# A graph layer's edge pass, sum passes and last pass: first sum pass cut to the first class, rows stored from SyncE, dense result in blocks of twenty columns

**Profiler page.** How to read it: one execution, slowest core, us unless ns; L and a number is a source line. 1 busy time by engine, 2 the same in 40 slices (tenths; PEclk the granted TensorE clock), 3 DMA queues, 4 the chain that set the end, 5 groups by cost and what they waited for, 6 DMA issues and landing times. The chain is left out here.

```text
span 3955.6 us, 70841 instructions
## 1 busy us (share of the span) xinstructions
PE 2082.8 (53%) x10111; PEld 1254.5 (32%) x10111; DVE 2810.3 (71%) x12909; ACT 1992.3 (50%) x4945; POOL 2529.7 (64%) x2627
## 2 busy tenths in 40 slices
PE   7996554777777757777677675343333111111000
PEld 5774442444444423344445442111111000000000
DVE  8999999788788757877877787454555555555443
ACT  7998884566565535555555553555443212112332
POOL 5666662555555567777777774676666676666555
PEclk9999997999999967877877876555555555555555
DMA  3213442555555545555555553787555222222221
GB/s 113 90 23 86 107 106 65 157 167 159 163 161 161 160 107 120 119 114 117 119 115 117 119 116 66 183 203 185 152 149 138 56 53 55 54 54 58 60 54 42
DMA packets 775244, 439.41 MB, mean 111 GB/s; under 512 B 546657, under 2 KB 654120, under 8 KB 775085
## 3 DMA queue, kind: packets, MB, share of 16 engines
q1 hardware_dynamic: 505364, 237.54, 23.2%
q0 software_dynamic: 82944, 84.52, 10.6%
q10 hardware_dynamic: 186902, 117.03, 10.3%
HBM read 261.53 MB, written 179.97 MB: 112 GB/s over the span
## 5 line engine op out<-in xcount | busy, mean ns | idle before, releaser
L937 POOL DMA_INDIRECT rec<-rec_sb,pos x392 | 389.1, 993 | 327.2 <-issue 316.6
L1715 POOL DMA_INDIRECT out_x<-res_L,to_L x392 | 387.9, 990 | 242.0 <-ACT res_L L1744 139.1
L1078 POOL DMA_INDIRECT nd_M<-nd,at_M x400 | 395.9, 990 | 143.5 <-issue 122.8
L1083 POOL DMA_INDIRECT pair_M<-x_ext,at_M x400 | 378.4, 946 | 122.0 <-issue 122.0
L855 PE MATMUL gps<-table,hiT 125*128 125x400 bf16 x1568 | 339.3, 365 | 180.1 <-DVE picked L789 179.0
L1535 ACT ACTIVATE node_H<-node_H,mean,M2n 125x64 f32<-125x64 f32 x800 | 275.9, 427 | 282.5 <-issue 203.4
L1105 PE MATMUL back_M<-ident,sums_M 128*128 128x128 f32 x784 | 232.9, 390 | 169.6 <-issue 169.6
L766 DVE SCALAR_TENSOR_TENSOR eq<-srcbc,recs,mask 128x128 bf16<-128x128 f32 (+3 forms) x392 | 196.0, 553 | 137.8 <-DMA srcbc<-src_rows 137.6
L1601 PE MATMUL zT_H<-ident,z_H 128*64 128x128 f32 x416 | 126.3, 407 | 317.2 <-issue 238.7
L1738 ACT ACTIVATE std_L<-M_L,coef 128x2 f32<-128x2 f32 x196 | 56.8, 290 | 458.2 <-DVE M_L L1828 458.2
L1855 PE MATMUL zT_L<-ident,z_L 128*64 128x128 f32 x200 | 60.7, 407 | 417.6 <-issue 304.7
(11 more groups left out here) (301 smaller groups left out, 7145.7 us busy)
## 6 DMA issues: line engine op xcount, KB each, us to landing
tab<-far_sum_M ACTq DMA_DIRECT2D x196, 256.0 KB
hibc_f<-dst_hi_rows SPq DMA_DIRECT2D x98, 256.0 KB
hibc<-hi_rows SPq DMA_DIRECT2D x98, 256.0 KB, 3.3
srcbc<-src_rows SPq DMA_DIRECT2D x98, 256.0 KB, 4.2
x_ext<-wide SPq DMA_DIRECT2D x100, 231.0 KB
wide<-in_x SPq DMA_DIRECT2D x100, 224.0 KB
chunk_M<-in_x SPq DMA_DIRECT2D x100, 224.0 KB
node_H<-in_x ACTq DMA_DIRECT2D x100, 224.0 KB
```

The costliest lines, as they stand in the source:

```text
L937: pool.indirect_dma_start(out=d.rec, out_offset=bass.IndirectOffsetOnAxis(ap=pos[:, s, j:j + 1], axis=0), in_=rec[:, s, j, :], in_offset=N ...
L1078: pool.indirect_dma_start(out=nd[:, s, j, :], out_offset=None, in_=d.nd, in_offset=bass.IndirectOffsetOnAxis(ap=at[:, s, j, 0:1], axis=0), ...
L1083: pool.indirect_dma_start(out=pair[:, s, j, C:C + EXT], out_offset=None, in_=d.x_ext, in_offset=bass.IndirectOffsetOnAxis(ap=at[:, s, j, 1 ...
L1715: pool.indirect_dma_start(out=d.out, out_offset=bass.IndirectOffsetOnAxis(ap=to[:, s, j:j + 1], axis=0), in_=res[:, s, j, :], in_offset=No ...
```

**Starting point.**

| what | value |
|---|---|
| time, median of 3 runs | 3959.15 us (3955.93 to 3962.03) |
| the profiled execution | 3957.34 us, span 3955.6 us |
| DVE, GpSimd (POOL) busy | 2810.3 us (71%), 2529.7 us (64%) |
| PE, ACT busy | 2082.8 us (53%), 1992.3 us (50%) |
| start of H5, of H2, of the last pass | 2481.0, 2951.4, 3054.0 us |
| DMA in 2482 to 2800, 2952 to 3050, 3060 to 3480 us | 194, 155, 54 GB/s |

**Task.**

```python
x = layernorm(x + segment_max(relu(concat(x[tgt], x[src] - x[tgt]) @ W + b), tgt))     # first layer
norm = deg_inv_sqrt[row] * deg_inv_sqrt[col]
coeffs = softmax(W2 @ relu(W1 @ [mean of x, statistics] + b1) + b2)                  # six numbers
result = coeffs[0] * x; tx = x
for k in range(1, 6):
    tx = segment_sum(norm[:, None] * tx[col], row, num_segments=N)
    result = result + coeffs[k] * tx
x = layernorm(x + result)                                                           # second layer
```

**Change tried.** H5 runs over the 9 rounds of the first class alone. What it did for the other 16 rounds is done in the last pass: the last pass's gather brings rows of 192 values in place of 128 (the table `tab1` holds the far sum from below, the far sum and the row), ScalarE scales the third part (`near_part`) and VectorE adds it (`add_near`). The tables are laid out anew: `own` holds far sum and row and takes the place of `x1`, H5 gathers 128 values in place of 64, and the last pass loads both own parts with one DMA. In the edge pass SyncE stores the rows to three tables, four turns behind its loads, in one queue with them; ScalarE issues no stores, and makes the rows three turns behind in place of two. The dense result goes by 20 columns in place of 8, and its 40 blocks are divided 8, 8, 12 and 12 among the sum passes (160, 160, 240 and 240 columns). In the rounds without gathers of the last pass, ScalarE takes the four deviations first and the copies of the targets, which wait for earlier scatters, after them.

```diff
 REC_W = 17
 EXT = C + 2
 KN = 8
-NCH = NC // KN
+KD = 20
+NCH = NC // KD
 ROUNDS = 49
-TAIL_W = (NPOS + P - ROUNDS * 1024) * 2 * C // P
+TAIL_W = (NPOS + P - ROUNDS * 1024) * 3 * C // P
 SPLIT = (0, 112, NP)
...
-    d.x1 = dram("x1", [NPOS + P, C], FP32)
-    d.tab = [dram(f"tab{t}", [NPOS + P, 2 * C], FP32) for t in range(2)]
+
+    d.tab = [dram("tab0", [NPOS + P, 2 * C], FP32), dram("tab1", [NPOS + P, 3 * C], FP32)]
+    d.own = dram("own", [NPOS + P, 2 * C], FP32)
...
-            sum_pass(nc, d, k, "H5", 5, gather=d.x1, chunks=(0, 52))
-            sum_pass(nc, d, k, "H4", 4, gather=d.tab[0], store=d.tab[1][:, C:2 * C], chunks=(52, 68))
-            sum_pass(nc, d, k, "H3", 3, gather=d.tab[1], store=d.tab[0][:, C:2 * C], chunks=(68, 84))
-            sum_pass(nc, d, k, "H2", 2, gather=d.tab[0], store=d.tab[1][:, C:2 * C], chunks=(84, NCH))
+            sum_pass(nc, d, k, "H5", 5, gather=d.own, chunks=(0, 8))
+            sum_pass(nc, d, k, "H4", 4, gather=d.tab[0], store=d.tab[1][:, 0:C], chunks=(8, 16))
+            sum_pass(nc, d, k, "H3", 3, gather=d.tab[1], store=d.tab[0][:, 0:C], chunks=(16, 28))
+            sum_pass(nc, d, k, "H2", 2, gather=d.tab[0], store=d.tab[1][:, 0:C], chunks=(28, NCH))
             last_pass(nc, d, k)
...
-        row = sb("row", [P, NS, GT, C])
-        far_sum = sb("far_sum", [P, NS, GT, 2 * C])
+        given = sb("given", [P, NS, GT, 3 * C])
+        row, far_sum = given[:, :, :, 2 * C:3 * C], given[:, :, :, C:2 * C]
...
-            with sp.Fori(0, NI) as i:
-                for s in range(NS):
-                    load(i, s)
+            def give(i, s):
+                again, = settle(sp, k, i + 1)
+                sp.wait_ge(far_back[s], again)
+                sp.wait_ge(row_ready[s], again)
+                sp.dma_start(records(d.tab[1], i, s), given[:, s]).then_inc(row_away[s], 16)
+                sp.dma_start(records(d.tab[0], i, s), given[:, s, :, 0:2 * C]).then_inc(row_away[s], 16)
+                sp.dma_start(records(d.own, i, s), given[:, s, :, C:3 * C]).then_inc(row_away[s], 16)
+
+            turns(sp, NI - 1, NS, (0, load), (4, give))
+            give(NI - 1, 0)
+            give(NI - 1, 1)
+            for s in range(NS):
+                groups = NI if s < 2 else NI - 1
+                sp.wait_ge(row_away[s], groups * 48)
...
             def give_sums(i, s):
                 act.wait_ge(u_done[s], i + 1)
-                act.wait_ge(sum_away[s], i * 32)
-                act.activation(far_sum[:, s, :, 0:C], back[s % 2][:, :, 0:C], ACT.Copy).then_inc(far_back[s], 1)
-                act.wait_ge(far_back[s], i + 1)
-                for t in d.tab:
-                    act.dma_start(records(t, i, s), far_sum[:, s]).then_inc(sum_away[s], 16)
+                act.wait_ge(row_away[s], i * 48)
+                act.activation(far_sum[:, s], back[s % 2][:, :, 0:C], ACT.Copy).then_inc(far_back[s], 1)
...
                 n, b = two_on(i, s)
                 act.wait_ge(shift_done[b], n + 1)
                 act.wait_ge(row_summed[s], i)
-                act.wait_ge(row_away[s], i * 16)
+                act.activation(ends[:, s], k.ends[:, tiles(i, s)], ACT.Copy)
                 for j in range(GT):
                     last = act.activation(row[:, s, j], u[:, s, j], ACT.Identity, scale=rstd[:, b, GT + j:GT + j + 1],
                                           bias=shift[:, b, GT + j:GT + j + 1])
                 last.then_inc(row_ready[s], 1)
-                act.wait_ge(row_ready[s], i + 1)
-                act.dma_start(records(d.x1, i, s), row[:, s]).then_inc(row_away[s], 16)
             act.wait_ge(begun, 1)
-            turns(act, NI - 1, NS, (1, source), (1, far), (0, turned), (1, pair_turned), (2, give_sums), (0, deviation),
-                  (2, make_rows))
-            for s in range(NS):
-                groups = NI if s < 2 else NI - 1
-                act.wait_ge(sum_away[s], groups * 32)
-                act.wait_ge(row_away[s], groups * 16)
+            turns(act, NI - 1, NS, (1, source), (1, far), (0, turned), (1, pair_turned), (3, make_rows), (2, give_sums),
+                  (0, deviation))
+            make_rows(NI - 1, 1)
...
                 for j in range(GT):
                     dve.bn_stats(st[:, s, j], rows[:, s, j, 0:C])
                 dve.wait_ge(small[s], i * SMALL + 1)
-                dve.tensor_copy(k.ends[:, tiles(i, s)], ends[:, s])
                 dve.scalar_tensor_tensor(k.to[:, tiles(i, s)], goes_on[:, s], FAR, rows[:, s, :, C + 1], ALU.mult, ALU.add)
...
         z = sb("z", [P, NS, HT, C])
         sums = sb("sums", [C, NS, HPOS])
         back = sb("back", [P, NS, HT, C])
-        node = sb("node", [NP, NS, KN, C])
+        node = sb("node", [NP, NS, KD, C])
...
         leaves = 16 * len(stores)
         block = scope.enter_context(nc.Block())
         def rounds(eng):
...
-            return eng.value_load(k.rounds[0:1, column:column + 1], min_val=2, max_val=ROUNDS)
+            return eng.value_load(k.rounds[0:1, 0:1], min_val=2, max_val=ROUNDS)
         def rounds_more(eng):
-            column = 3 if first else 1
-            return eng.value_load(k.rounds[0:1, column:column + 1], min_val=1, max_val=ROUNDS - 1)
+            return eng.value_load(k.rounds[0:1, 1:2], min_val=1, max_val=ROUNDS - 1)
         @block.gpsimd
...
             c0, c1 = chunks
             def columns(i, s):
-                return ds(i * (NS * KN) + (s + c0) * KN, KN)
+                return ds(i * (NS * KD) + (s + c0) * KD, KD)
             def load(i, s):
...
             def load(i, s):
                 before, = settle(sp, k, i)
                 sp.wait_ge(back_ready[s], before)
-                sp.dma_start(own[:, s], position_rows(d.tab[0][:, 0:C], i, s)).then_inc(own_in[s], 16)
+                sp.dma_start(own[:, s], position_rows(d.tab[0][:, C:2 * C], i, s)).then_inc(own_in[s], 16)
             def give(i, s):
...
             return [[sem(f"{nm}{s}_L") for s in range(NS)] for nm in names]
         at, to = sb("at", [P, NS, HT], U32), sb("to", [P, NS, HT], U32)
-        rows = sb("rows", [P, NS, HT, 2 * C])
-        own, row = sb("own", [P, NS, HT, C]), sb("row", [P, NS, HT, C])
+        rows = sb("rows", [P, NS, HT, 3 * C])
+        both_own = sb("own", [P, NS, HT, 2 * C])
+        own, row = both_own[:, :, :, 0:C], both_own[:, :, :, C:2 * C]
+        near = sb("near", [P, NS, HT, C])
+        weighed = sb("weighed", [P, NS, HT, C])
+        Dk = sb("Dk", [P, NT])
         value, z = sb("value", [P, NS, HT, C]), sb("z", [P, NS, HT, C])
         sums = sb("sums", [C, NS, HPOS])
...
             def load(i, s):
                 before, = settle(sp, k, i)
                 sp.wait_ge(y_done[s], before)
-                sp.dma_start(own[:, s], position_rows(d.tab[0][:, 0:C], i, s)).then_inc(own_in[s], 16)
-                sp.dma_start(row[:, s], position_rows(d.x1, i, s)).then_inc(own_in[s], 16)
+                sp.dma_start(both_own[:, s], position_rows(d.own, i, s)).then_inc(own_in[s], 16)
             n, end = rounds(sp), rounds_end(sp)
...
                 act.wait_ge(away[s], i * (HT * 16))
                 act.activation(to[:, s], k.to[:, position_tiles(i, s)], ACT.Copy).then_inc(to_ready[s], 1)
+            def near_part(i, s):
+                act.wait_ge(gathered[s], i * (HT * 16) + HT * 16)
+                act.wait_ge(z_ready[s], i)
+                for j in range(HT):
+                    last = act.activation(near[:, s, j], rows[:, s, j, 2 * C:3 * C], ACT.Copy,
+                                          scale=Dk[:, ds(i * (NS * HT) + (s * HT + j), 1)])
+                last.then_inc(near_ready[s], 1)
+
             def deviation(i, s):
                 act.wait_ge(M2_done[s], i + 1)
...
-            staggered(act, more, NS, (0, target), (0, deviation), (1, result))
+            act.wait_ge(blank, 3)
+            staggered(act, more, NS, (1, near_part), (3, deviation), (4, target), (4, result))
             with act.Fori(n, end) as i:
                 for s in range(NS):
-                    target(i, s)
                     deviation(i, s)
                 for s in range(NS):
+                    target(i, s)
                     result(i, s)
...
             used = ROUNDS * NS * HT
             dve.memset(Dc[:, used:], 0.0)
             dve.tensor_scalar(Dc[:, 0:used], k.Ds[:, 0:used], k.coef[:, 1:2], None, ALU.mult).then_inc(blank, 1)
-            dve.wait_ge(blank, 2)
+            dve.tensor_scalar(Dk[:, 0:used], k.nd[:, 0:used, 0], k.coef[:, 1:2], None, ALU.mult).then_inc(blank, 1)
+            dve.wait_ge(blank, 3)
             def fetch(i, s):
...
-                dve.scalar_tensor_tensor(value[:, s], rows[:, s, :, 0:C], k.coef[:, 2:3], rows[:, s, :, C:2 * C],
+                dve.scalar_tensor_tensor(value[:, s], rows[:, s, :, C:2 * C], k.coef[:, 2:3], rows[:, s, :, 0:C],
                                          ALU.mult, ALU.add).then_inc(value_ready[s], 1)
             def weigh(i, s):
```

(62 more changed lines are left out.)

**Forecast.** GpSimd's indirect DMAs were taken to bound every stage touched, with ScalarE becoming the bound in H3 and H2. Sum: 3959 - 170 + 40 + 30 - 80 = 3779 us; predicted 3780 us, range 3725 to 3840.

**After the run.** Change in run time: -3.6%.

The changed kernel takes 3815.27 us (median of 8 runs, 3807.49 to 3823.88) against 3957.99 us of the kernel before in the same runs: ratio 0.964, 95% interval 0.9628 to 0.9652. It is faster by 143 us.

The account below looks back on a forecast made before the run.

Parts of the forecast that it names:

- The edge pass, counted at nothing: Edge pass: GpSimd's 720 gathers take 697 us, the 221 us between are all issue; moving stores to SyncE gains nothing.
- The forecast's way to a slower kernel: Edge pass: SyncE's queue holds loads behind old rows; a turn grows from 10.2 to 12.7 us, total 4030 us; slower 0.04.
- The first sum pass, 170 us less: H5: 16 rounds of 8 gathers go, worth 157 to 181 us, taken as 170.
- The dense columns, 40 us more in the third and fourth sum passes and none in the second: H3 and H2: 240 columns each for 128 make ScalarE the bound, about 20 us more per pass, 40 in all.
- the forecast's 20 us: H3 and H2, each: ScalarE's twelve blocks of 20 take about 121 us, over the 102 us the gathers need.
- The added sum in the last pass, up to 30 us: Last pass, 100 turns with gathers: a VectorE operation of about 295 ns before GpSimd's release adds up to 30 us.
- The last 24 rounds, 80 us less: Last pass: with deviations first, eight scatters a round run without waiting for ScalarE, about 3.3 us a round, 80 us.

**Why the prediction was right.**

Forecast were 3780 us, 3725 to 3840; the kernel took 3815.27 us, 143 us less than before. The main cause is that 16 of the 25 rounds of the first sum pass are gone (149 us in that pass; with these rounds put back, and what replaced them in the last pass taken out, the kernel took 3955.98 us beside 3949.77 us of the kernel before). The second gain, 69 us, is the order on ScalarE in the last 24 rounds. Of the two, 59 us are given back in the other three sum passes, where gathered rows land later beside the larger blocks of the dense result and ScalarE has more of it to do, 13 us in the last pass with its added sum, and 4.5 us ahead of the sum passes, which is within the spread of the runs. The forecast of the total was helped by luck: its terms were too hopeful by 55 us together (21 in the first sum pass, 13 in the second, 6 in the third and fourth, 11 in the last rounds, 4.5 ahead of the passes), and 17 us of that were covered because the added sum was counted at its upper limit.

- **The edge pass, counted at nothing: right.** GpSimd had only issue between its 800 indirect gathers, and they took 1018.1 us before and 1017.6 us after, though VectorE's wait for ScalarE fell from 165.5 to 9.9 us in the same stretch. The forecast's way to a slower kernel, loads held up behind stores in SyncE's queue, did not happen.
- **The first sum pass, 170 us less: mechanism right, size too large.** 16 rounds were worth 162.5 us with all rounds put back. But the pass went from 267.2 to 118.0 us, 149 us, because the 9 rounds that stay ran at 10.0 to 14.5 us in place of 10.1.
- **The dense columns, 40 us more in the third and fourth sum passes and none in the second: the step that failed.** Measured were +24 and +21 us there, +13 us in the second pass, and 15 us in the first hidden in its gain. I had named ScalarE, with 240 columns, as the bound. It is one of two. The other, which I had not seen, is the landing of the gathered rows: beside blocks of 20 columns a gather came every 1.50 to 1.59 us, beside blocks of 8 columns every 1.26 to 1.31 us. The gather itself still takes GpSimd 946 ns. VectorE waits longer for the rows (54.7 us for 35.5 in the fourth pass) and so hands out the addresses of the next turn later; each of the 37 longer gaps on GpSimd ended 0.76 to 0.77 us after VectorE's cast of those addresses, though the profile calls the gap issue.

  The rate is not the reason: at 222 GB/s by 8 columns the pace was 1.31 us, at 220 GB/s by 20 columns 1.59 us. With the same 20 columns moved in pieces, in runs of memory of at most 2048 bytes in place of 5120, and every second column left unscaled, the pace was 1.30 us at 193 GB/s in the second pass, though still 1.44 us at 209 GB/s in the first, and the last gathers of the four passes started 8 to 17 us earlier, which is 53 to 84% of the delay. So most of the delay goes with whole rows of 5120 bytes moved at once; whether by the length of the runs or by the size of each DMA is not shown, since the pieces changed both.

  The Trainium skill, DMA: Bandwidth & Descriptors, section Queues, rings and completion order, says that each DMA engine goes round its queues and drains a whole packet of one before it turns to the next. The numbers go the way of that rule, as rows of 512 bytes landed later beside longer runs, but no trace here shows in which order an engine served its queues.

  That ScalarE would bind too was shown as well: in the run with pieces (at about the same time for each block) the last gathers of the third and fourth passes started 99 and 94 us after the pass began, yet the passes took 115.3 and 115.9 us. By that, ScalarE alone costs 13 to 14 us in each of the two; the forecast's 20 us came near the measured 24 and 21 only because the late rows, which it did not count, add the rest.
- **The added sum in the last pass, up to 30 us: right, 13 us.** GpSimd's wait for results grew from 56.3 to 67.0 us. Without the scaling and the addition, with rows as wide, the 100 turns took 560.8 us for 570.4, and 557.4 before; about 3 us are left for the wider rows and all else.
- **The last 24 rounds, 80 us less: right, 69 us.** With only ScalarE's order put back (copies of targets first), they took 344.9 us, as before (344.2), for 275.1. GpSimd's scatters now have 0.30 us of issue between them and no wait. The forecast took the whole wait off; but where a wait ends no issue is counted, and the idle time as a whole fell from 121.6 / 178 = 0.68 to 0.30 us a scatter, 73 us over the 192 scatters.

With the dense result by 8 columns and all else changed the kernel took 3831.14 us, 23 us more than with 20 (an estimate of 3808 us beside the same runs, 0.964 of the 3949.77 us that the kernel before took there). Fewer, larger blocks pay on ScalarE in the last two of the sum passes, 142.4 and 164.1 us by 8 columns (224 and 256 of them) for 126.1 and 123.8 by 20 (240 each), and cost in the first two, 103.2 and 101.9 us by 8 columns for 118.0 and 114.7 by 20.

**What to carry to other kernels.**

In the edge pass, whose bound engine had 0.31 us of issue between its instructions and nothing else, relief of the others gained nothing. In such a stage look for whole rounds of that engine that can go, and for a wait that stands ahead of independent work in an engine's order. Do not trust "issue" by its name: compare each gap with the shortest one between two like instructions (here 0.30 us), and where it is longer, look for what another engine finished just before the gap ended. Where small indirect gathers set the pace, larger blocks for the bulk transfers beside them saved issue time here but made the gathered rows land later, so read the pace of the gathers with the blocks in flight and without. Handing out the addresses some turns earlier might hide the late landing; no run tried it. When work is shared anew among passes, check both engines of each pass, since two may end within 10 us of each other.

**What the runs showed of the hardware.**

In the kernels before and after, the time that an indirect gather of 128 rows keeps GpSimd busy hardly goes with the length of a row: in the sum passes 946 ns for 256 bytes and 944 to 949 ns for 512; in the last pass 975 ns for 512 bytes (before) and 980 ns for 768 (after). Two gathers with nothing to wait for stand 0.30 us apart. What changes beside longer runs is when the rows land: VectorE's wait for them in the fourth sum pass was 54.7 us beside runs of 5120 bytes, and 34.7 us beside runs of 2048 bytes and 35.5 us before. On GpSimd it shows as longer "issue", 40.1 us over 72 gathers beside runs of 5120 bytes and 20.7 us beside runs of 2048 bytes. At each of the 37 longer gaps of the changed kernel's sum passes, GpSimd's gather started 0.76 to 0.77 us after VectorE had finished writing its addresses.
